# Ternary quantisation inside a GRU and FFN kernel: six units of 1024 weights on VectorE, signed weights cast by ScalarE

**Profiler page.** The page is one execution under the profiler, slowest core; times in us unless marked ns, Lnnn a source line. Parts: engine busy times, 40 slices in busy tenths (PEclk is TensorE's granted clock), DMA queues, the critical chain, the costliest instruction groups (busy, mean ns, idle before and its releaser), DMA issues.

```text
span 376.7 us, 5881 instructions
## 1 busy us (share of the span) xinstructions
PE 350.5 (93%) x1959; PEld 300.8 (80%) x1962; DVE 258.6 (69%) x484; ACT 221.4 (59%) x434; POOL 199.3 (53%) x165
## 2 busy tenths in 40 slices
PE   6957787788999999999999999999999999999995
PEld 3745566567888889888988888888988898888885
DVE  3499999997586566856585558656685658556644
ACT  5755576554746655666745574665566674547650
POOL 1067765585555536444625555553644472557882
PEclk9998888999999999999999999999999999999998
DMA  7980000370001000100010000100010001000101
GB/s 241 375 359 2 2 0 0 113 334 1 3 3 54 1 2 0 56 0 0 0 56 0 0 0 3 53 0 0 0 56 0 0 0 58 0 0 2 56 2 56
DMA packets 5394, 17.75 MB, mean 47 GB/s; under 512 B 386, under 2 KB 2050, under 8 KB 4996
## 3 DMA queue, kind: packets, MB, share of 16 engines
q1 hardware_dynamic: 5380, 17.57, 12.1%
HBM read 13.38 MB, written 4.19 MB: 47 GB/s over the span
## 4 chain that ended last, share of the span: by engine, by line
PE 75%; DVE 15%; issue 6%; DMA 1%; ACT 1%; SPq 0%; POOL 0%; DVEq 0%; POOLq 0%
PE ps_out L757 15%; PE ps_gate L718 14%; PE ps_up L718 13%; PE ps_rz L699 3%; PE ps_rz L700 3%; PE ps_rz L703 3%; PE ps_n L675 3%; PE ps_rz L675 3%; PE ps_n L676 3%; PE ps_n L678 3%; PE ps_rz L676 3%; PE ps_rz L678 3%; DVE q_sk L571 2%; DVE wguT L578 2%; PE ps_hT L711 2%
## 5 line engine op out<-in xcount | busy, mean ns | idle before, releaser
L311 POOL TENSOR_TENSOR hid_lo<-work,hid_hi 128x512 fp32r<-128x512 f32 x63 | 83.9, 1333 | 123.0 <-ACT hid_hi L378 123.0
L318 POOL TENSOR_TENSOR sq_sum<-sq_sum,work 128x512 f32<-128x512 f32 x54 | 70.8, 1310 | 0.0
L524 DVE TENSOR_TENSOR work<-work,ps_gate 128x512 f32<-128x512 f32 x64 | 43.8, 685 | 38.9 <-ACT work L374 38.1
L718 PE MATMUL ps_up<-grp_hi,wguT 128*128 128x512 f32 x118 | 47.4, 402 | 5.3 <-DVE work L534 5.3
L718 PE MATMUL ps_gate<-grp_hi,wguT 128*128 128x512 f32 x128 | 51.4, 401 | 0.0
L718 PE MATMUL ps_gate<-grp_lo,wguT 128*128 128x512 f32 x128 | 50.8, 397 | 0.0
L378 ACT CAST hid_hi<-work 128x512 fp32r<-128x512 f32 x63 | 38.8, 616 | 19.2 <-DVE work L534 19.2
L350 ACT ACTIVATE rz<-ps_rz 128x512 f32<-128x512 f32 x32 | 19.1, 596 | 50.8 <-PE ps_rz L703 50.8
L498 DVE TENSOR_TENSOR r_hn<-rz,ps_n 128x256 f32<-128x256 f32 x32 | 13.4, 419 | 48.7 <-PE ps_n L678 48.7
L534 DVE TENSOR_TENSOR work<-work,ps_up 128x512 f32<-128x512 f32 x59 | 40.5, 687 | 8.7 <-PE ps_up L718 7.2
L718 PE MATMUL ps_up<-grp_lo,wguT 128*128 128x512 f32 x118 | 46.4, 393 | 0.0
(11 more groups left out here) (115 smaller groups left out, 772.1 us busy)
## 6 DMA issues: line engine op xcount, KB each, us to landing
x_all<-in_x_dram SPq DMA_DIRECT2D x1, 4096.0 KB, 12.2
out_dram<-o_st SPq DMA_DIRECT2D x7, 512.0 KB, 2.7
xT_all<-in_x_dram SPq DMA_DIRECT2D x1, 3072.0 KB, 19.5
x_all<-in_L_ffn_w_gate_up_dram SPq DMA_DIRECT2D x4, 512.0 KB, 9.2
x_all<-in_L_ffn_w_proj_dram SPq DMA_DIRECT2D x1, 1024.0 KB, 12.7
work<-in_L_cond_W_ih_dram SPq DMA_DIRECT2D x2, 384.0 KB, 4.2
work<-in_L_cond_W_hh_dram SPq DMA_DIRECT2D x2, 384.0 KB, 5.9
xT_all<-in_x_dram SPq DMA_DIRECT2D x1, 768.0 KB, 8.4
```

The costliest lines, as they stand in the source:

```text
L311: nc.gpsimd.tensor_tensor(hid_lo[:, j % RING], hid[:, j % 2], f32(hid_hi[:, j % RING]), ALU.subtract).then_inc(hid_lo_ok, 1)
L318: nc.gpsimd.tensor_tensor(sq_sum[:], sq_sum[:], hid_sq[:, j % 2], ALU.add).then_inc(sq_added, 1)
L524: nc.vector.tensor_tensor(gsg[:, j % 2], sg[:, j % 2], ps_gate[:, j % 2], ALU.mult).then_inc(gsg_ok, 1)
L718: mm = pe.matmul(bank, w, part[:, k].rearrange("p s b -> p (s b)"), start=(k == 0 and i == 0), stop=(k == KD - 1 and i == 1))
```

**Old kernel.**

- time, median of 3: 377.59 us (377.42 to 377.64)
- span of the profiled execution: 376.7 us
- PE busy: 350.5 us (93%)
- DVE busy: 258.6 us (69%)
- ACT busy: 221.4 us (59%)
- POOL busy: 199.3 us (53%)

**Reference program.**

```python
def cell(h, x):                                   # 32 steps, one after the other
    r = sigmoid(i_r + h_r); z = sigmoid(i_z + h_z)   # gi = x @ W_ih + b_ih, gh = h @ W_hh + b_hh
    n = tanh(i_n + r * h_n)
    h_new = (1.0 - z) * n + z * h

def ternary_quant(w_fp32, g=64):                  # in bf16, groups of 64 weights
    w = w_fp32.astype(bfloat16)
    w_g = w.reshape(-1, g)
    scale = clip(mean(abs(w_g), axis=-1, keepdims=True), 1e-08, None)
    q = clip(round(w_g / scale), -1, 1)
    w_hat = (q * scale).reshape(w.shape)
    return w + stop_gradient(w_hat - w)

gate, up = split(h @ ternary_quant(w_gate_up).T)  # w_gate_up 2048 x 256, w_proj 256 x 1024
hn = rms_norm(silu(gate) * up)
out = x + hn @ ternary_quant(w_proj).T
```

**Change tried.** The quantisation is cut into six units of 1024 weights per partition, one unit per step in steps 0 to 5. All of its arithmetic after the means is done by VectorE in bf16: two `tensor_scalar` (half the scale, the scale) and five `tensor_tensor` (mask, masked scale, difference, sum, sign). GpSimd takes no part in it. The signed weight is written in bf16 into the room of `q_keep`, and ScalarE casts it to four bytes one step later. In the GRU cell `(1-z)*n + z*h` becomes `z*h - (z-1)*n`: the separate `1-z` goes, and its product becomes one `scalar_tensor_tensor`. The last `q_sign` is written after step 4 rather than after step 5.

```diff
+        row_tiles = (0, HT, 4, HT + 4)
+        units = [("gu", r) for r in row_tiles] + [("pj", j) for j in (0, 4)]
+        def unit_of(g, s):        # u = GS * g + s
+        def unit_after(g, s):     # u = GS * g + s + 1
+        def unit_before(g, s):    # u = GS * g + s - 1
...
 # GpSimd
-            for s in range(GS + 1):
-                if s < GS:
-                    ... xT_lo
-                straight_through(2 * s)
-                straight_through(2 * s + 1)
+            for s in range(GS):
+                ... xT_lo
...
 # ScalarE
+            def q_weights(u):
+                act.wait_ge(q_signed_ok, u + 1)
+                nc.scalar.copy(unit_part(u, wguT, wpT), q_keep[:]).then_inc(q_w_ok, 1)
             def q_means(u):
-                b = u % 2
                 act.wait_ge(q_sum, u + 1)
-                if u >= 2:
-                    act.wait_ge(q_scale_ok, u - 1)
-                nc.scalar.activation(q_mean[:, b], q_sum_bank(u), ACT.Copy,
-                                     scale=1.0 / QG).then_inc(q_mean_ok, 1)
+                if u:
+                    act.wait_ge(q_half_ok, u)
+                nc.scalar.activation(q_mean[:], q_sums, ACT.Copy, scale=1.0 / QG).then_inc(q_mean_ok, 1)
...
                     if not (last and s >= 2):
                         input_hi(t + 2, s % 2)
-                    if ffn:
-                        for u in summed(g, s):
-                            q_means(u)
+                    for u in unit_before(g, s):
+                        q_weights(u)
                     n_gate(t)
+                    for u in unit_of(g, s):
+                        q_means(u)
                     if not (last and s == 3):
                         seed_n(t + 1)
...
                     state_hi(t, s)
-                    for u in started(g, s):
+                    for u in unit_after(g, s):
                         q_abs_of(u)
...
-                    for u in started(g, s)[:1]:
+                    for u in unit_after(g, s):
                         q_signs(u)
...
 # VectorE
-                nc.vector.tensor_scalar(omz[:], rz[:, D:2 * D], -1.0, 1.0, ALU.mult, ALU.add)
...
-                nc.vector.tensor_tensor(omz_n[:], omz[:], n_act[:], ALU.mult).then_inc(omz_n_ok, 1)
-                dve.wait_ge(omz_n_ok, t + 1)
-                nc.vector.tensor_tensor(h_nat[:, s % 2, :], omz_n[:], zh[:], ALU.add).then_inc(h_ok, 1)
+                nc.vector.scalar_tensor_tensor(out=zm_n[:], in0=rz[:, D:2 * D], scalar=1.0, in1=n_act[:],
+                                               op0=ALU.subtract, op1=ALU.mult).then_inc(zm_n_ok, 1)
+                dve.wait_ge(zm_n_ok, t + 1)
+                nc.vector.tensor_tensor(h_nat[:, s % 2, :], zh[:], zm_n[:], ALU.subtract).then_inc(h_ok, 1)
...
+            def scales(u):
+                dve.wait_ge(q_mean_ok, u + 1)
+                nc.vector.tensor_scalar(q_half[:], q_mean[:], 1e-8, 0.5, ALU.max, ALU.mult)
+                nc.vector.tensor_scalar(q_scale[:], q_mean[:], 1e-8, None, ALU.max).then_inc(q_half_ok, 1)
+            def ternary(u):
+                b = u % 2
+                dve.wait_ge(q_half_ok, u + 1)
+                if u:
+                    dve.wait_ge(q_w_ok, u)
+                nc.vector.tensor_tensor(q_keep[:], q_half[:], q_abs[:, b], ALU.is_lt).then_inc(q_keep_ok, 1)
+                dve.wait_ge(q_keep_ok, u + 1)
+                nc.vector.tensor_tensor(q_hat[:], q_keep[:], q_scale[:], ALU.mult).then_inc(q_hat_ok, 1)
+            def straight_through(u):
+                b = u % 2
+                dve.wait_ge(q_hat_ok, u + 1)
+                nc.vector.tensor_tensor(q_diff, q_hat[:], q_abs[:, b], ALU.subtract).then_inc(q_diff_ok, 1)
+                dve.wait_ge(q_diff_ok, u + 1)
+                nc.vector.tensor_tensor(q_mag, q_abs[:, b], q_diff, ALU.add).then_inc(q_mag_ok, 1)
+            def signed(u):
+                dve.wait_ge(q_mag_ok, u + 1)
+                dve.wait_ge(q_sign_ok, u + 1)
+                nc.vector.tensor_tensor(q_keep[:], q_mag, q_sign[:, u % 2], ALU.mult).then_inc(q_signed_ok, 1)
...
 # VectorE, each step: scales(u) after new_state, and after state_lo (and the feed-forward part)
+                    for u in unit_of(g, s):
                         ternary(u)
+                        straight_through(u)
+                        signed(u)
...
 # TensorE
-                    pe.wait_ge(q_w_ok, HT + j // 2 + 1)
+                    pe.wait_ge(q_w_ok, 5 + j // 4)
                     pe.wait_ge(q_mean_ok, NU)
```

More of the change, by code:

```diff
@@ L102, in gru_ffn @@
         n_act = sb("n_act", [P, D])
-        omz = sb("omz", [P, D])
         zh = sb("zh", [P, D])
-        omz_n = sb("omz_n", [P, D])
+        zm_n = sb("zm_n", [P, D])
         h_nat = sb("h_nat", [P, 2, D])
@@ L115, in gru_ffn @@
         wpT = sb("wpT", [P, HT, D], F32R)
[L116 to L121, removed]
+        q_abs = sb("q_abs", [P, 2, 2, 512], BF16)
+        q_sign = sb("q_sign", [P, 2, 2, 512], BF16)
+        q_mean, q_scale, q_half, q_keep, q_hat = (
+            sb(n, [P, 2, 512], BF16) for n in ("q_mean", "q_scale", "q_half", "q_keep", "q_hat"))
         q_ones = sb("q_ones", [P, P], BF16)
@@ L154, in gru_ffn @@
         q_abs_ok, q_sign_ok, q_mean_ok = sem("q_abs_ok"), sem("q_sign_ok"), sem("q_mean_ok")
-        q_scale_ok, q_keep_ok, q_sk_ok, q_w_ok = (sem(n) for n in
-                                                  ("q_scale_ok", "q_keep_ok", "q_sk_ok", "q_w_ok"))
-        q_diff_ok, q_mag_ok = sem("q_diff_ok"), sem("q_mag_ok")
+        q_half_ok, q_keep_ok, q_hat_ok = sem("q_half_ok"), sem("q_keep_ok"), sem("q_hat_ok")
+        q_diff_ok, q_mag_ok, q_w_ok = sem("q_diff_ok"), sem("q_mag_ok"), sem("q_w_ok")
+        q_signed_ok = sem("q_signed_ok")
         rz_sum, n_sum, hT = sem("rz_sum"), sem("n_sum"), sem("hT")
@@ L162, in gru_ffn @@
         rz_seed, n_seed = sem("rz_seed"), sem("n_seed")
-        r_hn_ok, n_pre_ok, zh_ok, omz_n_ok, h_ok, h_lo, x_lo = (
-            sem(n) for n in ("r_hn_ok", "n_pre_ok", "zh_ok", "omz_n_ok", "h_ok", "h_lo", "x_lo"))
+        r_hn_ok, n_pre_ok, zh_ok, zm_n_ok, h_ok, h_lo, x_lo = (
+            sem(n) for n in ("r_hn_ok", "n_pre_ok", "zh_ok", "zm_n_ok", "h_ok", "h_lo", "x_lo"))
         grp_hi_ok, grp_lo_ok = sem("grp_hi_ok"), sem("grp_lo_ok")
@@ L187, in state @@
             return new[:, :, s, :] if s < GS - 1 else grp[:, :, s, :]
-        units = [("gu", k, r) for r in (0, HT) for k in range(KD)]
-        units += [("gu", k, r) for r in (4, HT + 4) for k in range(KD)]
-        units += [("pj", 0, j) for j in range(0, HT, 2)]
+        row_tiles = (0, HT, 4, HT + 4)
+        units = [("gu", r) for r in row_tiles] + [("pj", j) for j in (0, 4)]
         NU = len(units)
[L195 to L217, removed]
+        def unit_of(g, s):
+            u = GS * g + s if isinstance(g, int) else NU
+            return (u,) if u < NU else ()
+        def unit_after(g, s):
+            u = GS * g + s + 1 if isinstance(g, int) else NU
+            return (u,) if u < NU else ()
+        def unit_before(g, s):
+            u = GS * g + s - 1 if isinstance(g, int) else NU
+            return (u,) if 0 <= u < NU else ()
         def unit_part(u, gate_up, proj):
-            kind, k, r = units[u]
+            kind, r = units[u]
             if kind == "gu":
-                return gate_up[:, k, r * P:(r + 4) * P]
-            return proj[:, r:r + 2, :].rearrange("p j d -> p (j d)")
+                return gate_up[:, :, r * P:(r + 4) * P]
+            return proj[:, r:r + 4, :].rearrange("p j d -> p (j d)").rearrange("p (a c) -> p a c", a=2)
+        q_sums = ps_out[:].rearrange("p s d -> p (s d)").rearrange("p (a c) -> p a c", a=2)
         block = ctx.enter_context(nc.Block())
@@ L283, in _ @@
                 nc.gpsimd.memset(block_ones, 1.0).then_inc(consts, 1)
-            def straight_through(u):
-                if u == 0:
-                    pool.wait_ge(consts, 6)
-                b = u % 2
-                pool.wait_ge(q_scale_ok, u + 1)
-                if u >= 2:
[L293 to L298, removed]
-            for s in range(GS + 1):
-                if s < GS:
-                    pool.wait_ge(x_hi, s + 3)
-                    nc.gpsimd.tensor_tensor(xT_lo[:, s % 2], xT_all[:, :, s + 2, :], f32(xT_hi[:, s % 2]),
-                                            ALU.subtract).then_inc(x_lo_early, 1)
-                straight_through(2 * s)
-                straight_through(2 * s + 1)
+            for s in range(GS):
+                pool.wait_ge(x_hi, s + 3)
+                nc.gpsimd.tensor_tensor(xT_lo[:, s % 2], xT_all[:, :, s + 2, :], f32(xT_hi[:, s % 2]),
+                                        ALU.subtract).then_inc(x_lo_early, 1)
             def tile(G, j):
@@ L334, in iteration @@
                         finish(g - 2)
-                    if isinstance(g, int) and g == 1 and j == 1:
-                        for u in range(FIRST_LATE, NU):
-                            straight_through(u)
```

(57 more changed lines are left out.)

**Predicted.** Before step 7 VectorE sets the pace, with ScalarE the rival limit after the change; from step 7 TensorE does. Four steps gain 7.5 us, steps 4 to 6 about 3: 377.6 - 10.5, about 367 us, range 361.5 to 372.

**After the run.** The edit saved 3.5% of the run time.

The kernel after takes 364.42 us (median of 4, 363.67 to 365.45) against 377.50 us (median of 4, 377.17 to 377.64): a ratio of 0.9647, 95% interval 0.9624 to 0.9670, so 13.1 us less between the medians. The ratio is estimated over all the runs and differs a little from the quotient of the medians. The profiled executions span 376.7 and 363.0 us. VectorE's busy time fell from 258.6 to 234.0 us, GpSimd's from 199.3 to 164.5 us; ScalarE's rose from 221.4 to 225.6 us; TensorE went from 350.5 to 345.6 us, in as many matmuls.

What follows compares the result with a forecast made beforehand.

Steps and rivals of the forecast that it cites:

- From step 7 on TensorE is always busy, so only an earlier start counts: From step 7 on: TensorE busy 9.90 of 9.90 us, its work unchanged; the shorter GRU formula gives nothing there.
- The passes beside GpSimd are slow, a bf16 pass of 1024 alone takes 0.6 us: Quantisation on VectorE: without GpSimd, 0.6 us per bf16 `tensor_tensor` of 1024, 0.35 per `tensor_scalar`, 3.7 us a unit.
- All twelve GpSimd passes of the quantisation go: Quantisation: GpSimd loses all its passes, counted as twelve; no time of its own.
- 8.0 us a step in group 0, because ScalarE's cast stands ahead of tanh and the mean ahead of the state cast; 7.5 us gained: Four steps of group 0: 8.0 us each against 9.9 us, a gain of 7.5 us.
- The other 1.0 us, put on for ScalarE: Group 0 steps: ScalarE as rival limit, so 8.0 us a step where VectorE's chain is about 7 us.
- Steps 4, 5 and 6 take 12, 11.3 and 11 us, for 3 us gained: Steps 4 to 6: ScalarE near 11 us, GpSimd's feed-forward tiles and the last mean limit the gain to about 3 us.
- The way to a slower kernel: bf16 passes of about 1.3 us, held up by GpSimd in steps 4 and 5: about 380 us; slower given 0.04.

**Why the prediction was right, and where it was off.**

The forecast was 367 us (361.5 to 372), a gain of 10.5 us; measured were 364.42 us and 13.1. The mechanism was right; the sum came near partly because errors in it cancelled. The main cause of the measured outcome is that GpSimd no longer works beside VectorE in steps 0 to 3. With four GpSimd passes of 512 a step put back there, on scratch data that nobody waits for, the changed kernel took 376.37 us (ratio 0.9985 to the kernel before): nearly the whole gain was gone, and steps 0 to 3 took 41.22 us in place of 30.40. And with only GpSimd's two passes moved to VectorE the old kernel took 370.37 us (ratio 0.9796), over half of it. Larger passes are a second part: with each of the five passes of 1024 split in two, the changed kernel took 367.72 us (ratio 0.9738), some 3.4 us more.

- "From step 7 on TensorE is always busy, so only an earlier start counts": right. That stretch took 283.4 us in both traces. The shorter cell formula, which saves a VectorE pass in all 32 steps, gave the old kernel 0.2% alone (377.04 us).
- "The passes beside GpSimd are slow, a bf16 pass of 1024 alone takes 0.6 us": the mechanism is right: a bf16 pass of 512 took 1.38 us beside GpSimd in the kernel before, and 0.42 us once GpSimd's two passes were moved to VectorE. The size is a little low: 1024 take 0.69 us, at a pitch of 0.73. A unit takes 5 x 0.73 + 2 x 0.34 = 4.3 us, not 3.7. The Trainium skill has in "VectorE: DVE Perf Modes", section "The perf-mode tier table", that `tensor_tensor` runs twofold at most in bf16 and unsped in fp32, and `tensor_scalar` in bf16 fourfold; the trace agrees, with 0.69 us for 1024 bf16 and for 512 four-byte values alike (these with one input from PSUM), and 0.42 us for the scale of 1024. From 512 to 1024 values a bf16 `tensor_tensor` takes 0.27 us more and a `tensor_scalar` 0.14.
- "All twelve GpSimd passes of the quantisation go": a misreading. Twelve is the number of units; each had two passes, and GpSimd's instructions fell from 165 to 141. Nothing in the sum used the number.
- "8.0 us a step in group 0, because ScalarE's cast stands ahead of tanh and the mean ahead of the state cast; 7.5 us gained": the mis-sized term. The steps took 7.34, 7.66, 7.75 and 7.65 us, and 9.0 us were gained. Two errors partly cancelled here. The forecast had about 7 us for VectorE's chain, with a unit at 3.7 us; at the 4.3 us that a unit takes this is 7.6 us, which is what the steps took. The other 1.0 us, put on for ScalarE, was hardly there: ScalarE does come near its limit (7.24 of 7.75 us busy), but most waits for it are short. The chain of waits of the kernel after in step 1 (start us, us, what):

```profile
21.24 0.70 DVE q_keep L516
21.96 0.81 ACT wguT L347
22.92 0.42 ACT n_act L307
23.36 0.44 DVE zm_n L443
23.82 0.44 DVE h_nat L446
```

  The cast delays tanh by 0.2 us (the input of tanh was ready at 22.72), and in step 3 as much; in step 2, where ScalarE began it late, by 0.75 us (30.39 to 31.14). The mean and the bias copy behind it end at 24.73 us, when TensorE has just transposed the state (24.74), so they delay nothing. The cast also paid for itself: taken back to VectorE, whose last pass then lasts 1.22 us in place of 0.69, it left the kernel at 368.26 us, 1.1% more.
- "Steps 4, 5 and 6 take 12, 11.3 and 11 us, for 3 us gained": the sum nearly held, 34.7 us for 34.3, but not its parts. Step 4 took 10.77 us, step 5 12.75, as long as before. The forecast had ScalarE near 11 us of work in both; it was busy 9.65 and 7.85. It had also named the meeting of the bf16 passes with GpSimd's feed-forward tiles, without a size: two passes of step 5 took 1.67 us in place of 0.69, and one in step 4. With those GpSimd tiles cut to a few columns (their low parts and squares left out) step 4 fell to 9.80 us, step 5 to 10.80 us and the kernel to 361.32 us. That step 6 came at 11.17 us for the forecast 11 is luck: part of it ran with TensorE at 1.2 GHz, which no term held, and with a granted clock of 1.00 it took 9.57 us.
- 2.1 us of the 13.7 us between the profiles were in no term; the stretches that the forecast summed gained 11.6. The 2.1 us lie ahead of step 0. 0.4 us are an earlier end of a load, the rest TensorE's rate: in the chain of waits of the kernel before, a pass of the first state product takes 0.43 us,

```profile
13.49 0.43 PE ps_rz L699
```

  and in that of the kernel after 0.23 us:

```profile
12.28 0.23 PE ps_rz L627
```

  The instructions are the same, and the granted clock of the stretch from 12 to 14 us reads 1.00 in both. In the eight profiles of this study step 0's candidate began between 14.51 and 16.67 us, also in kernels that differ in nothing ahead of it, so I take no part of it for the change; whether it contributes to the 13.1 us between the medians is open.
- The way to a slower kernel (passes of 1.3 us, no faster than four-byte ones, and held up by GpSimd in steps 4 and 5; 380 us) came in its second part alone: three passes were held, but a free one took 0.69 us.

**What to carry to other kernels.**

A pass on GpSimd is not free merely because GpSimd would be idle: what it costs is read from the VectorE passes that run beside it. Where the same operation shows two durations in one trace (0.28 and 1.24 us here), look at what GpSimd does in the longer one, and count the held passes times the difference. Where VectorE bounds a stretch, give it the work alone, in large bf16 passes, and leave casts to ScalarE as long as the next step does not wait for them; once another engine bounds the stretch, saving a VectorE pass pays nothing.

**What the runs showed of the hardware that I had not expected.**

- Beside GpSimd the duration of a VectorE pass goes by GpSimd's pass and not by its own size: 512 bf16 values took 1.38 us in the kernel before, 1024 took 1.41 us in the changed kernel with the scratch load, against 0.42 and 0.69 us alone. A hold costs 0.96 us for 512 values in the one and 0.72 for 1024 in the other, so half-size passes more than double the loss per value. GpSimd pays too: its `sq_sum` took 1.73 us between two such passes, 1.28 to 1.30 us elsewhere in steps 5 to 7.
- Passes that read PSUM were not held: `work<-work,ps_gate` took 0.69 us at 60.00 in the kernel after, while GpSimd's `hid_lo` and `sq_sum` ran. The four-byte `zh<-rz,h_nat`, with both inputs in SBUF, took 1.16 us at 90.38 for its usual 0.42. The Trainium skill says in "SBUF — State Buffer", section "Who interferes with whom", that a VectorE instruction with at most one SBUF input, outside the two-port modes, does not contend with GpSimd; the trace agrees.
- After a slow step 5, TensorE had a mean granted clock of 0.67 from 68.4 to 73.6 us in the kernel after (part of it at 1.2 GHz, part at 2.4), and its step 6 took 11.17 us. Just before, from 62.0 to 68.4 us, TensorE had been busy 4.62 of 6.40 us. The kernel with its passes in halves had as slow a step 5 (13.21 us), with TensorE busy 2.60 of 5.00 us from 68 to 73 us, and yet a clock of 1.00 and 9.57 us in step 6. So 1.6 us of a step came or went with the clock, for the same instructions on TensorE; what decided between the two is open.
